# A transformer stack on eight cores: the stages behind the experts placed in one block by a planner

### What is the reference?

```python
x = _L0(x, cond, ctx)                                       # evidence, router and experts
x = x + g1 * self_attn(ln(x) mod, windows of 64, rolled)    # self1
x = x + g2 * topk_cross_attn(ln(x) mod, ctx, top 16)        # cross1
x = x + g3 * (silu(a) * b @ w_m2)                           # mlp1
x = x + g4 * self_attn(ln(x) mod)                           # self2, full
x = x + cross_attn(ln(x), ctx)                              # cross2, all 1601 keys
x = x + g5 * gelu_mlp(ln(x) mod)                            # mlp2
x = x + cross_attn(ln(x) mod, ln(ctx) mod)                  # cross3, all 1601 keys

def topk_cross_attn(h, ctx):                                # per head
    scores = einsum('bqhd,bkhd->bhqk', q, k) / sqrt(8)      # 256 x 1601
    top_s, top_i = top_k(scores, 16)
    o = softmax(top_s) @ v[top_i]
    return o @ w_co + b_co
```

### What does the change do?

All stages behind the experts become one block, `net`. A planner (`plan`) lists every piece of work of two lanes (x: the three cross attentions; s: the two self attentions; with the small stages between them) as a task with an engine, an assumed length, what it comes after, a rank, and the PSUM banks that it takes and gives back. `arrange` plays these tasks through and writes down one fixed order of instructions for each engine, and the bank of each task. The cross attentions run in the order cross1 batch 0, cross1 batch 1, cross2 batch 0, cross2 batch 1, cross3 batch 0, cross3 batch 1; the small stages and the self attention of one batch are placed between the steps of the other's cross attention. The full cross attentions score four heads into two banks, and one exponential takes 1024 columns. The values are stored with a column of ones behind each head, and the weighing reads them at 32 columns in place, so GpSimd pads no copy. The windowed self attention scores only the diagonal blocks of 128. The inverse deviation is a power on GpSimd instead of a square root on ScalarE and a reciprocal. Queries and keys have no cleared rows behind the ones in use, so the clearing goes.

```diff
-PACE = {"topk": (34, 8, 5, 6, 8, 11, 14), "cross": (34, 3, 3, 4, 6, 8, 10), "self": (7, 2, 1, 1, 2, 3, 4)}
...
-def attention(nc, tag, X, q_parts, k_parts, v_rows, nk, w_sb, bias_row, gate, shared, store, next_k=None, topk=False, side=()):
...
-    SLOT, SLOTS = (4 * BANK, 1) if topk else (BANK, 3) if cross else (2 * BANK, 2)
-    ST_RING = 8 - SLOT // BANK * SLOTS - 1
...
+LANES = ("x", "s")
+STAGES = ("qkv1", "q1", "mlp1", "qkv2", "q2", "mlp2", "q3")
+EPS = {"q3": 1e-5}
+SELF_OF, CROSS_OF = {"qkv1": 0, "qkv2": 1}, {"q1": 0, "q2": 1, "q3": 2}
+SPLITS = {"qkv1": 2, "qkv2": 2, "q1": 1, "q2": 1, "q3": 1}
+SIDE = 2
+SIDE_ITEMS = [(layer, b, r, min(T, LC - r)) for layer in (1, 2) for b in range(B) for r in range(0, LC, T)]
+NCHX = (LC + 127) // 128
+SIZE = [min(128, LC - c * 128) for c in range(NCHX)]
+TAIL = LC // BANK * BANK
+P_RING = 6
+VW = H * (D + 1)
...
+class Steps:
+    def __init__(self, lane):
+        kinds = ("topk", "cross", "cross") if lane == "x" else ("window", "self")
+        self.lane = lane
+        self.instances = [(b, layer, kind) for layer, kind in enumerate(kinds) for b in range(B)]
+        self.steps = [(a, b, g, kind) for a, (b, _, kind) in enumerate(self.instances) for g in range(QUADS)]
+        self.chunks = NCHX if lane == "x" else QT
+        self.size = SIZE if lane == "x" else [128] * QT
+    def fills(self, n):
+        kind = self.steps[n][3]
+        if kind == "topk":
+            return [[(t, c0, min(LC, c0 + BANK), c0) for c0 in range(0, LC, BANK)] for t in range(HQ * QT)]
+        if kind == "cross":
+            return ([[(t, c0, c0 + BANK, 0)] for t in range(HQ * QT) for c0 in range(0, TAIL, BANK)]
+                    + [[(t, TAIL, LC, (t - t0) * (LC - TAIL)) for t in range(t0, t0 + HQ)] for t0 in range(0, HQ * QT, HQ)])
+        if kind == "window":
+            return [[(h * QT + qt, qt * 128, qt * 128 + 128, h * 128) for h in range(HQ)] for qt in range(QT)]
+        return [[(h * QT + qt, 0, T, (h - h0) * T) for h in (h0, h0 + 1)] for qt in range(QT) for h0 in (0, 2)]
+    def units(self, n):
+        if self.steps[n][3] in ("window", "cross"):
+            return [(c, tuple(range(HQ))) for c in range(self.chunks)]
+        return [(c, (h, h + 1)) for c in range(self.chunks) for h in (0, 2)]
+    def pairs(self):
+        return [tuple(range(c, min(c + 2, self.chunks))) for c in range(0, self.chunks, 2)]
+    def last_unit(self, n, c):
+        return max(u for u, (at, _) in enumerate(self.units(n)) if at == c)
...
+def plan(lanes):
+    tasks = {}
+    def add(engine, name, length, after, rank, takes=None, gives=()):
+        assert name not in tasks, name
+        tasks[name] = (engine, length, after, rank, takes, gives)
...
+    def small(b, t, after):
+        name, rank = STAGES[t], -1000 + 10 * t + b
+        one = "early" if b == 0 and t < 2 else "one"
+        add("DVE", ("stats", b, t), 0.85, after, rank)
+        add("POOL", ("root", b, t), 1.1, [(("stats", b, t), 0.15)], rank)
+        add("DVE", ("rows", b, t), 0.65, [(("root", b, t), 0.15)], rank)
+        add("PE", ("turnx", b, t), 0.7, [(("rows", b, t), 0.15)], rank, (one, ("turnx", b, t)))
+        add("ACT", ("xt", b, t), 0.6, [(("turnx", b, t), 0.2)], rank, None, [("turnx", b, t)])
+        ready = [(("xt", b, t), 0.15)]
...
+        both = SPLITS[name] == 2
+        add("PE", ("projqk", b, t), 1.2 if both else 0.7, ready, rank, (one, ("projqk", b, t)))
+        add("ACT", ("vals", b, t), 1.9 if both else 1.0, [(("projqk", b, t), 0.2)], rank, None, [("projqk", b, t)])
+        add("DVE", ("rem", b, t), 1.5 if both else 0.75, [(("vals", b, t), 0.15)], rank)
+        add("POOL", ("lo", b, t), 1.4 if both else 0.7, [(("rem", b, t), 0.15)], rank)
+        if both:
+            add("PE", ("projv", b, t), 0.8, ready, rank, (one, ("projv", b, t)))
+            add("DVE", ("vadd", b, t), 0.5, [(("projv", b, t), 0.2)], rank, None, [("projv", b, t)])
+        add("SP", ("store", b, t), 0.3, [(("lo", b, t), 0.15)] + ([(("vadd", b, t), 0.15)] if both else []), rank)
+        return [(("store", b, t), 2.2)]
...
+    def attend(lane, a, ready):
+        l, (b, layer, kind) = lane.lane, lane.instances[a]
+        base = -1000 + 10 * (0 if layer == 0 else 3) + b + 5 if l == "s" else 10 * a
+        one = "early" if l == "s" and a == 0 else "one"
...
+            for i in range(nf):
+                rank = base + g - 1 - lead + i / nf if l == "x" else base
+                after = loaded if i == 0 else [(("fill", l, n, i - 1), 0)]
+                if i == 0 and n > 0:
+                    after = after + [(("fill", l, n - 1, len(lane.fills(n - 1)) - 1), 0)]
+                if kind == "topk":
+                    add("PE", ("fill", l, n, i), 0.75, after, rank, ("four", ("fill", l, n, i)))
+                    follow = [(("second", l, n, i - 2), 0)] if i > 1 else [(("second", l, n - 1, nf - 2 + i), 0)] if n > 0 else []
+                    add("DVE", ("red", l, n, i), 3.8, [(("fill", l, n, i), 0.15)] + follow, rank, None, [("fill", l, n, i)])
+                    earlier = [(("second", l, n, i - 1), 0)] if i > 0 else [(("second", l, n - 1, nf - 1), 0)] if n > 0 else []
+                    add("DVE", ("second", l, n, i), 1.85, [(("red", l, n, i), 0)] + earlier, rank)
+                else:
...
+            for u, (c, heads) in enumerate(units):
+                rank = base + g + u / len(units) if l == "x" else base
+                after = [(("shiftD", l, n), 2.0)] if u == 0 else [(("st", l, n, u - 1), 0)]
+                if u == 0 and n > 0:
+                    after = after + [(("st", l, n - 1, len(lane.units(n - 1)) - 1), 0)]
+                add("PE", ("st", l, n, u), 0.47 if kind == "cross" else 0.24 if l == "x" else 0.4, after, rank, ("two" if kind == "cross" else "unit" if l == "x" else one, ("st", l, n, u)))
+                ready_at = [(("st", l, n, u), 0.2)]
+                if kind == "topk":
+                    earlier = (n, u - 1) if u > 0 else (n - 1, len(units) - 1) if n > 0 else None
+                    add("ACT", ("below", l, n, u), 0.63, ready_at + ([(("below", l, *earlier), 0)] if earlier else []), rank)
+                    add("PE", ("mask", l, n, u), 0.24,
+                        [(("below", l, n, u), 0.15)] + ([(("mask", l, *earlier), 0)] if earlier else []), rank - 0.1)
+                    ready_at = [(("mask", l, n, u), 0.2)]
+                if u > 0 or n > 0:
+                    ready_at = ready_at + [(("exp", l, n, u - 1) if u > 0 else ("exp", l, n - 1, len(lane.units(n - 1)) - 1), 0)]
+                first = u == 0 or units[u - 1][0] != c
+                add("ACT", ("exp", l, n, u), 1.2 if kind == "cross" else 0.66, ready_at, rank, ("probs", ("probs", l, n, c)) if first else None, [("st", l, n, u)])
+            for k, pair in enumerate(lane.pairs()):
+                after = [(("exp", l, n, lane.last_unit(n, pair[-1])), 0.15)]
+                if k == 0:
+                    after = after + [(("vload", l, a), 6.0 if l == "x" else 2.2)]
+                    if n > 0:
...
+    for j, (layer, b, r, n) in enumerate(SIDE_ITEMS):
+        rank, part = 500 + j, n / T
+        add("SP", ("sidein", j), 0.06, [(("side", j - SIDE), 0.2)] if j >= SIDE else [], rank)
+        add("PE", ("side", j), 1.4, [(("sidein", j), 2.2)], rank, ("one", ("side", j)))
+        free = [(("sidekeep", j - SIDE), 2.2)] if j >= SIDE else []
+        add("ACT", ("sidea", j), 1.35, [(("side", j), 0.2)] + free, rank, None, [("side", j)])
+        add("POOL", ("sidel", j), 1.4, [(("sidea", j), 0.15)], rank)
+        add("ACT", ("sidem", j), 0.42, [(("sidel", j), 0.15)], rank)
+        add("POOL", ("sidelo", j), 0.68, [(("sidem", j), 0.15)], rank)
+        add("SP", ("sidekeep", j), 0.12, [(("sidelo", j), 0.15)], rank)
...
+    for b in range(B):
+        ready = []
+        for t, name in enumerate(STAGES):
+            ready = small(b, t, ready)
+            if name in SELF_OF:
+                ready = attend(s, SELF_OF[name] * B + b, ready)
+            elif name in CROSS_OF:
+                ready = attend(x, CROSS_OF[name] * B + b, ready)
+        add("SP", ("out", b), 0.06, ready, 0)
...
+def arrange(tasks):
+    engines = ("PE", "ACT", "DVE", "POOL", "SP")
+    free_at, order = {e: 0.0 for e in engines}, {e: [] for e in engines}
+    end, slot, before = {}, {}, {}
+    slots = {("bank", i): (0.0, None) for i in range(8)}
+    slots.update({("probs", i): (0.0, None) for i in range(P_RING)})
+    held = {}
+    waiting = {name: len(task[2]) for name, task in tasks.items()}
...
+        if what == "score":
+            return [("bank", i) for i in (0, 1, 2)]
+        single = [("bank", i) for i in (4, 5, 6)]
+        if topk_left["reds"] == 0:
+            single.append(("bank", 3))
+        if what == "early" and topk_left["fills"] == len(topk):
+            single += [("bank", i) for i in range(4)]
+        if what != "unit" and topk_left["reds"] == 0:
+            single += [("bank", i) for i in range(3)]
...
```

(162 more changed lines are left out.)

1372 lines of the change are left out of this document (630 added, 742 removed).

### Where does the old version spend its time?

One profiled execution on the slowest core, in us unless ns is written; L12 is line 12 of the kernel. 1 busy time (PEld: TensorE's weight loads), 2 busy tenths in 40 slices (PEclk: granted clock), 3 DMA queues, 4 the chain that ended last, 5 costly groups with the idle time before them and its releaser, 6 DMA issues. The chain is left out here.

```text
span 1265.8 us, 17648 instructions; the slowest of 8 cores (1245.5 to 1265.8 us)
## 1 busy us (share of the span) xinstructions
PE 931.7 (74%) x6414; PEld 490.0 (39%) x6414; DVE 774.9 (61%) x1214; ACT 678.8 (54%) x1280; POOL 153.5 (12%) x380
## 2 busy tenths in 40 slices
PE   6546894664665767766677764766999985699997
PEld 5424773322442222223223243331555543155553
DVE  3344213533567999999999023436888822788880
ACT  0333222443435666766667842441787883188787
POOL 4010011103543000000000001102000000100000
PEclk9977985776567897899989876775999997699999
DMA  3697502204963012001101112103122220314100
GB/s 92 169 167 200 107 3 76 60 10 129 131 122 67 1 35 61 20 15 35 30 1 30 30 33 87 51 8 84 36 66 65 51 56 14 84 35 90 42 2 9
DMA packets 75211, 76.05 MB, mean 60 GB/s; under 512 B 10215, under 2 KB 66679, under 8 KB 72983
## 3 DMA queue, kind: packets, MB, share of 16 engines
q1 hardware_dynamic: 75126, 74.93, 26.6%
HBM read 51.62 MB, written 23.09 MB: 59 GB/s over the span
## 5 line engine op out<-in xcount | busy, mean ns | idle before, releaser
L963 ACT ACTIVATE cross_probs<-cross_st_ps,cross_exp_bias 128x512 f32<-128x512 f32 (+1 forms) x624 | 398.5, 693 | 53.1 <-PE cross_st_ps L848 53.1
L831 PE MATMUL cross_s_ps<-ks_cross,qs_cross 128*128 128x512 bf16 (+1 forms) x768 | 233.5, 372 | 79.6 <-DVE cross_rest L1032 54.2
L1042 DVE TENSOR_REDUCE cross_partial<-cross_s_ps 128x1 f32<-128x512 f32 (+1 forms) x416 | 251.5, 662 | 53.8 <-PE cross_s_ps L831 53.8
L848 PE MATMUL cross_st_ps<-qs_cross,ks_cross 128*128 128x256 bf16 (+1 forms) x1248 | 239.0, 280 | 12.9 <-ACT cross_probs L963 10.2
L951 ACT ACTIVATE cross_below<-cross_st_ps 128x512 bf16<-128x512 f32 (+1 forms) x208 | 125.2, 602 | 103.8 <-PE cross_st_ps L848 103.3
L869 PE MATMUL cross_pv_ps<-cross_probs,cross_v_pad 128*32 128x256 f32 (+1 forms) x2496 | 177.9, 401 | 2.3 <-ACT cross_probs L963 2.1
L848 PEld LDWEIGHTS cross_st_ps<-qs_cross,ks_cross 128*128 128x128 bf16 (+1 forms) x1248 | 110.2, 101 | 116.4 <-ACT cross_probs L963 33.4
L831 PEld LDWEIGHTS cross_s_ps<-ks_cross,qs_cross 128*128 128x128 bf16 x768 | 69.7, 103 | 192.8 <-DVE cross_rest L1032 64.8
L1028 DVE MAX8 cross_top_a<-cross_s_ps 128x8 f32<-128x1601 f32 x64 | 116.4, 1819 | 44.3 <-PE cross_s_ps L831 44.3
L1020 DVE MAX8 cross_top_b<-cross_rest 128x8 f32<-128x1601 f32 x64 | 116.3, 1819 | 0.0
L1032 DVE MATCH_REPLACE8 cross_rest<-cross_top_a,cross_s_ps 128x1601 f32<-128x1601 f32 x64 | 116.2, 1816 | 0.0
(11 more groups left out here) (264 smaller groups left out, 1019.1 us busy)
## 6 DMA issues: line engine op xcount, KB each, us to landing
ks_cross<-k_cross SPq DMA_DIRECT2D x72, 300.2 KB
cross_v_nat<-v_cross SPq DMA_DIRECT2D x6, 768.0 KB
k_cross<-w_first_sb SPq DMA_DIRECT2D x24, 192.0 KB
qs_cross<-q_parts SPq DMA_DIRECT2D x24, 150.0 KB, 6.9
q_parts<-cross_q_parts SPq DMA_DIRECT2D x18, 192.0 KB, 2.2
v_cross<-w_mod_sb SPq DMA_DIRECT2D x24, 128.0 KB
qs_self<-q_parts SPq DMA_DIRECT2D x16, 150.0 KB, 2.6
k_cross<-ctx_parts SPq DMA_DIRECT2D x6, 384.0 KB, 7.3
```

The lines of the kernel that those rows point to most:

```text
L831: last = pe.matmul(s_ps[:, at:at + c1 - c0], qs[g][:, h, qt * 128:qt * 128 + 128], ks[g][:, h, c0:c1], start=True, stop=True)
L848: last = pe.matmul(bank("unit", s, u)[0:size[c], i * nq * 128:(i + 1) * nq * 128], ks[g][:, h, c * 128:c * 128 + size[c]], qs[g][:, h, q0 ...
L963: act.activation(probs[0:n, at_chunk % P_RING, p0:p0 + BANK], bank("unit", s, u)[0:n, :], ACT.Exp, bias=exp_bias[0:n, :]).then_inc(p_ready, 1)
L1042: dve.tensor_reduce(out, s_ps[:, at:at + k * width].rearrange("p (k n) -> p k n", k=k), AX.X, ALU.max, negate=True).then_inc(s_free, 1)
```

### What were the times without the change?

| what | us |
|---|---|
| time, median of 3 runs (1261.23 to 1273.29) | 1266.84 |
| the profiled execution's time | 1267.53 |
| its span on the slowest core, core 1 | 1265.8 |
| PE busy in the span | 931.7 |
| DVE busy | 774.9 |
| ACT busy | 678.8 |
| POOL busy | 153.5 |
| mean granted TensorE clock of core 1, share of full | 0.841 |

### What happened to the run time?

Change in run time: -5.3%.

The changed kernel takes 1197.99 us (median of 4 runs, 1196.08 to 1206.53) where the kernel before takes 1264.03 us (median of 4); the ratio is 0.9474, with a 95% interval of 0.9409 to 0.9539. It is 5% faster, where the prediction had 1057 us, 16% faster. Later runs are given as ratios to the kernel before, measured beside them on the same chip; in microseconds they are that ratio times 1264.

What follows compares the result with a forecast made beforehand. Behind 195 us, VectorE bounds the top-16 attention and TensorE the full cross attentions. 195, 60, 352, 315 and 40 us make 962; about 40 and 35 us of moved work and 20 us of waits give 1057 us, range 990 to 1130.

Steps and rivals of the forecast that it cites:

- ahead of the first small stage: Everything before the block behind the experts: 195 us, which stays on the path.
- until batch 0 has its first cross query: First self attention stretch: about 60 us stays on the path, a little over half of its 102 us.
- first top-16 step: First of eight top-16 attention steps, each put at 44 us, 352 us in all.
- seven more, with the inserted VectorE work: Remaining top-16 steps at 44 us each, plus about 40 us of VectorE time for work moved under the top-16 steps.
- sixteen full steps, with inserted work and waits: Full cross attentions: 19.7 us a step, 315 us; about 35 us of moved TensorE work; 20 us for fixed-order waits.
- tail: End of the last step: about 40 us, of which 28 us show in the last window of the profile.
- Nothing for the exponentials of 1024 columns: Full cross attentions: wide exponentials shorten ScalarE alone, which already has 21.0 us of waiting, so no gain is counted.
- The strongest way to slower, 1298 us: Fixed orders and three shared PSUM banks make engines wait every step: 54 us top-16, 31 us full; slower had chance 0.05.

### Why was the prediction wrong?

The direction was right, and the mechanism in the main. The kernel became 5% faster since small stages and self attentions of one batch run while the other batch's cross attention runs: with both batches tied together, stage by stage, and the same instructions, it took 1.0238 of the kernel before instead of 0.9474. The overlap is worth some 97 us. The size was wrong: 1057 us forecast, 1198 measured. Term by term, on the slowest core of the profiled execution:

| term of the sum | forecast us | measured us |
|---|---|---|
| ahead of the first small stage | 195 | 200 |
| until batch 0 has its first cross query | 60 | 85 |
| first top-16 step | 44 | 72 |
| seven more, with the inserted VectorE work | 308 + 40 | 357 |
| sixteen full steps, with inserted work and waits | 315 + 35 + 20 | 451 |
| tail | 40 | 31 |
| sum | 1057 | 1196 |

- **Sixteen full steps at 19.7 us, 35 us of inserted work, 20 us for waits: 81 us too little.** This is the step that failed. The 19.7 us were right where nothing disturbs (39 us for two steps), and the inserted stage that was tested does cost TensorE's own time, as priced: without the second self attention of batch 1 the kernel took some 25 us less, where 24 us had been taken for it (half of TensorE's 48.91 us in that stage of the kernel before). Two things were left out. First the boundaries between two instances (an instance is the cross attention of one batch in one layer): the shift rows, 6 KB, are issued behind 1.95 MB of key, query and value loads, TensorE waits 5.5 to 6.5 us, and the step takes 40, 40 and 30 us. With the shift sent ahead of the loads, and all work kept, these steps took 31, 26 and 26 us, the step between the top-16 and the full attentions 19 instead of 26, and the kernel some 34 us less (0.9205 of the kernel before). In the kernel before, the next batch's values were loaded two steps earlier (928.82 us, with the first shift that needs them at 961.45), so its rows of steady steps showed no such wait; a steady stretch says nothing of the boundary. Second, the sum had no term for mlp2 and the query of cross3, though they need TensorE under the full steps too. Once the boundary wait is out, an instance with them takes 92 us from shift to shift, against 79 us for four undisturbed steps: some 13 us for each batch, by this subtraction; no run left them out. The stretch from 714 to 880 us, where mlp1, the projections and the self attention of batch 1 run, took 33 us more than five steps and the 35 us priced for it; 7 of them are in the 34 us above, and the rest was not isolated.
- **60 us until the first query: 25 too little.** Half the time was taken for half the batches. But the first self attentions of both batches ran in this stretch: 64 of their score matmuls stand in 205 to 285 us, as many as the kernel before made for both batches in 195 to 297. Ten of the 28 projections of keys and values for the later layers stand there too. In 205 to 285 us TensorE is busy 49.00 of 80 us, VectorE 21.57 and ScalarE 35.53, so no engine is the limit. What each of the two costs there no run shows.
- **The first top-16 step at 44 us: 28 too little.** Most of the other projections of keys and values for the later layers stand ahead of its shift, as in the kernel before, where that step took 92 us. ScalarE waits 61.0 us for their stores. Planning them later brought the first shift 12 us forward and lengthened the next seven steps by 21 us, and the time stayed (0.9455 against 0.9474). So this work was moved by that and not hidden, and the sum had counted it as hidden. What it costs in all no run shows, since none left it out.
- **Seven top-16 steps with 40 us of VectorE work: right to 9 us, by luck.** The 40 us held half of VectorE's 37.77 us in the stretch of the first self attention, which did not come there; the rest of that term is 23 us. The seven steps grew by 49 us, from 308 to 357: VectorE was busy 29 us longer (327.68 against 298.35) and idle 20 us longer (29.3 against 9.7), and the sum had nothing for idle time here.
- **Nothing for the exponentials of 1024 columns: right.** With 512 columns and the shift sent first the ratio is 0.9157, with 1024 columns and the shift sent first 0.9205, and the intervals (0.9114 to 0.9200, 0.9160 to 0.9251) overlap. ScalarE waits for TensorE in either form. With 512 columns alone the kernel took 0.9190, but only since that order sent the shift rows 8.4 us after the value load, so that TensorE waited at most 1.03 us for them.
- **The strongest way to slower, 1298 us, did not come.** The steps that nothing disturbs kept their length.

The Trainium skill (DMA: Bandwidth & Descriptors, "Queues, rings and completion order") says that a DMA engine takes the descriptors of one ring in order. The trace agrees: 6 KB issued at 880.28 us let TensorE go on at 887.55 us behind the loads, and 2.1 us after the send in front of them.

### What carries over to other kernels?

When stages are overlapped, check in the order that was made that each piece did move: here the first self attention of batch 1 stayed in front. Then price each moved piece at the time it takes from the engine that limits where it lands: under a stage whose limit it shares, the one piece tested here was not hidden at all. Then look at the moments when one instance hands over to the next, since steady rows do not show them: there loads that had been spread out meet, and a small transfer that an engine waits for is better issued ahead of the large ones that it does not yet need (34 us here). When an early stretch is shortened, check that the following one does not take the time back.

### What did the runs show of the hardware?

- After a wait of 5.52 us TensorE's granted clock stood at 0.50 (1.2 GHz) from 884 to 903 us, though the engine was busy nearly all the time from 888 us on, rose to 1.00, and fell to 0.50 once more from 912 to 920 us, behind a stretch in which it made single matmuls with 0.2 us of idle time between them. In the run with the shift sent ahead of the loads the same matmuls with the same idle time (901 to 904 us) left the clock at 1.00, so that stretch alone does not explain the second fall. The two levels show in the same four matmuls: 1.04 and 0.60 us.
- The Trainium skill (TensorE: Matmul & The Clock Gate, "HAM oscillation — how this bites in real kernels") tells of matmuls that start slow again after each wait for a DMA. The trace agrees: 0.50 behind the waits at 882, 990 and 1097 us. The same page of the Trainium skill ("What's actually happening") ties the clock to how busy the engine has been. The run with 26 matmuls in the wait doesn't fit this as the profile counts busy time: its clock fell to 0.50 at 1116 us with the engine busy 2.00 of 2.00 us and no wait longer than 0.30 us in the 8 us before. Why it fell there stays open.
- An exponential of 1024 columns took 1111 ns and one of 512 took 686 ns, but neighbours overlap: two of 1024 in a row took 2.12 us, four of 512 in a row 2.42 us. Over the kernel ScalarE was busy 28 us less with the 208 wide ones (631.1 us against 659.2), 135 ns for each. They bought nothing here.
